# Sums of squares in a vision transformer's norm: the two channel halves added by TensorE instead of POOL, with a new order of the front

## The chip, the cores and the metric

One core of one Trainium2 chip. The metric is the device time of one execution in microseconds, median of several.

## What is computed

The reference takes 64 images of 3 x 96 x 96, cuts them into 36 patches of 16 x 16, and embeds each patch in 256 channels; with a class token that makes T = 37 tokens an image, 2368 in all. Then come an attention layer whose mask is a gate that accumulates over the tokens, a layer norm, a soft mixture of 64 experts, and another layer norm. The change touches the norm at the head of the attention layer, and the order of everything around it:

```python
norm = jnp.clip(jnp.linalg.norm(x, axis=-1, keepdims=True), 1e-12)
xn = x / norm * d ** 0.5 * gamma
a = xn @ W_a + b_a                     # gates: (re, im) per head and channel
mag = jnp.sqrt(re * re + im * im)
cum_log_r = jnp.cumsum(jax.nn.log_sigmoid(mag), axis=2)
cum_theta = jnp.cumsum(theta, axis=2)
a_cum_real = jnp.exp(cum_log_r) * jnp.cos(cum_theta)
q = q * a_cum_real;  k = k * (1.0 / jnp.clip(a_cum_real, 1e-10))
out = causal(q @ k.T) @ v
```

All of this is done in float32, which TensorE does in two passes: a product shows as two records of the matmul and two weight loads.

## The kernel before

Channels lie on the 128 partitions, so the 256 channels are two halves (KD = 2), and the tokens run along the free dimension. Images go in four blocks of 10, 18, 18 and 18 (the first index of all steps below), so a block has 370 or 666 columns. Within a block the tokens come in two time halves (19 and 18 tokens; columns 190 and 180, or 342 and 324). Behind the gates the work goes in 22 groups of three images (111 tokens).

A block passes through these steps in the front, before the mixture of experts (which starts near 380 us):

- SP loads x by colour channel; POOL sorts each piece (patch_order, L466 to L472). TensorE turns it (turn_patches, L1280), ScalarE copies it from PSUM (patch_copy, L556; VectorE shares this for block 0).
- TensorE embeds (embed, L1295 to L1304: 12 records, 3.29 us for a block of 18 at the full clock) and VectorE adds the position (embed, L804 to L814).
- ScalarE squares both channel halves (norm_square, L566 to L571). POOL adds the two halves (norm_fold, L483 to L487), n_fold is raised. TensorE sums over the partitions with a matrix of ones (norm_sum, L1309 to L1317), one product for each half of the columns, into banks 6 and 7. VectorE takes the maximum with 1e-24 (norm_max, L816), ScalarE takes logarithm and exponential (norm_log, norm_exp), VectorE refines (norm_refine, three instructions, L826 to L828) and scales (norm_scale, two, L835), and ScalarE reorders by token (token_order, two, L587).
- TensorE forms the gates (gate, L1333, eight records a call) in PSUM banks 0 and 1; ScalarE copies each out (gate_copy, L611), and works through gate_squares, gate_log, gate_mag, gate_exp, gate_log1p, gate_scale and phasor_plane, with gate_square, gate_sum, phasor_re and phasor_im on VectorE between them.
- VectorE runs the scan over the 36 remaining tokens of a block, two instructions a step (scan_products L873, scan_sums L880). The scan of a time half is followed by inverse_clamp, inverse_log and inverse_exp (ScalarE), inverse_rest and inverse_step.
- TensorE forms queries and keys (query, L1350, 64 calls of four records), VectorE projects each out of PSUM (project, L914), with two banks in turn. Then by group: scores (L1375), masks (VectorE), values, attended (L1389), out_product (L1401 and L1406), out_stats (VectorE, three parts), out_rstd (POOL, L477), out_shift or out_norm.

Each engine runs its own list, written out by hand in the kernel, and waits on semaphores. An instruction that waits holds back all that is behind it in that list. A few places matter here. POOL's list before: patch_order(0, ·), patch_order(1, ·), patch_order(2, 0) and (2, 1), norm_fold(0), the rest of patch_order, then norm_fold(1) to (3), then out_rstd. TensorE's list before has all four embeddings of block 0, then seven turnings of block 1, norm_sum(0), five more turnings; and for the fourth sum `gate(1, 1, 2); gate(1, 1, 3); norm_sum(3); gate(2, 0, 0)` followed by query(0) to query(16) and scores(0). The wqkv weights are asked for by SP when all embeddings are done (h0_cls).

The waits of the sum and the gate that the prediction follows are:

```python
pe.wait_ge(n_fold, q + 1)                        # norm_sum
need(pe, g_ev, u - 1)                            # gate: the bank must have been copied
act.wait_ge(i_x, gates_of(q, h) + 1)             # inverse_log: VectorE's clamp
dve.wait_ge(c_pl, gates_of(q, h) + 1)            # first scan step of a time half: phasor_plane
```

## Time and profile before

| | us |
|---|---|
| median of 3 runs | 865.34 (862.4 to 869.26) |
| profiled execution, device time | 864.77 |
| its span, first to last instruction | 863.1 |
| between the two | 1.7 |
| TensorE busy in the span | 816.5 (95%) |
| VectorE busy | 702.8 (81%) |
| ScalarE busy | 346.3 (40%) |
| POOL busy | 236.2 (27%) |
| granted TensorE clock, mean | 0.990 |

PE is TensorE's matmul, PEld its weight load, DVE VectorE, ACT ScalarE, POOL GpSimd, SP the DMA queue's issuer. Rows of the order of time give the start, the duration, the instruction, and in brackets the idle time of the engine before it and what ended that. Matmul records overlap at their ends, so a group of them lasts a little longer than the distance to the next group. The granted clock is a share of 2.4 GHz.

### The profile page before, as it was taken

The numbers are of one execution on the slowest core, as the hardware profiler recorded it, in microseconds if no ns is written. First come the engines' busy times: TensorE is split into PE (matmuls) and PEld (weight loads), VectorE is DVE, ScalarE is ACT, GpSimd is POOL, SyncE is SP. The second block draws the span as 40 slices with busy tenths as digits, with TensorE's granted clock in tenths as the row PEclk, the third lists the DMA queues.
The fourth block names the chain that finished last, engine by engine and source line by source line (L and its number), as shares of the span: only waits on it lengthen the run. The fifth ranks groups of instructions, "written<-read, shape, count | busy, mean of one in ns | idle before, by whom it ended". The sixth has DMA issues, their size and how long they took to land.

```text
span 863.1 us, 11256 instructions
## 1 busy us (share of the span) xinstructions
PE 816.5 (95%) x4154; PEld 577.8 (67%) x4154; DVE 702.8 (81%) x1159; ACT 346.3 (40%) x526; POOL 236.2 (27%) x185
## 2 busy tenths in 40 slices
PE   6899969998999999989999998999998899999997
PEld 5787647565666666755666664666655488888886
DVE  1339879998999996368999998999999699989882
ACT  2468684973863223344222332433332422222221
POOL 4320020001010210012222222222224356466561
PEclk9899979999999999999999999999999999999999
DMA  6610020000000032123544531153545633434400
GB/s 192 158 70 1 1 97 2 1 6 11 3 12 12 12 114 73 36 77 117 177 135 158 145 99 49 73 168 125 177 164 171 241 132 120 155 110 134 141 13 22
DMA packets 46204, 79.92 MB, mean 93 GB/s; under 512 B 6329, under 2 KB 34503, under 8 KB 46151
## 3 DMA queue, kind: packets, MB, share of 16 engines
q1 hardware_dynamic: 46151, 79.21, 27.9%
q8 instruction: 34, 0.56, 0.3%
q14 instruction: 19, 0.16, 0.1%
HBM read 54.43 MB, written 24.77 MB: 92 GB/s over the span
## 4 chain that ended last, share of the span: by engine, by line
PE 66%; DVE 18%; issue 8%; DMA 3%; POOL 3%; ACT 1%; SPq 1%; POOLq 0%; DVEq 0%; ACTq 0%
PE PS L1453 14%; PE PS L1441 13%; DVE arena L1068 8%; PE PS L1333 7%; PE PS L1350 7%; PE PS L1304 6%; PE PS L1406 4%; PE PS L1364 4%; PE PS L1375 2%; PE PS L1389 2%; PE PS L1291 1%; DMA arena<-lg_scratch 1%; POOL arena L530 1%; DMA arena<-in_L_tok_b_dram 1%; PE PS L1475 1%
## 5 line engine op out<-in xcount | busy, mean ns | idle before, releaser
L1441 PE MATMUL PS<-arena 128*128 128x512 f32 x304 | 140.6, 596 | 6.1 <-DVE arena L990 5.4
L1453 PE MATMUL PS<-arena 128*128 128x256 f32 x608 | 141.0, 381 | 0.0
L1453 PEld LDWEIGHTS PS<-arena 128*128 128x128 f32 x608 | 113.6, 189 | 33.9 <-issue 19.9
L1494 PE MATMUL PS<-arena 128*128 128x256 f32 x608 | 134.7, 378 | 0.0
L512 POOL TENSOR_TENSOR arena<-arena 128x1024 f32<-128x1024 f32 x38 | 72.2, 1901 | 201.2 <-DVE arena L997 196.7
L1494 PEld LDWEIGHTS PS<-arena 128*128 128x128 f32 x608 | 113.5, 189 | 15.9
L689 ACT ACTIVATE arena<-arena 128x1024 f32<-128x1024 f32 x38 | 40.2, 1058 | 170.9 <-DVE arena L983 170.9
L1441 PEld LDWEIGHTS PS<-arena 128*128 128x128 f32 x304 | 55.7, 189 | 59.1 <-issue 47.9
L526 POOL TENSOR_TENSOR arena<-arena 128x1024 f32<-128x1024 f32 x38 | 90.3, 2398 | 13.5 <-DVE arena L1075 13.5
L716 ACT ACTIVATE arena<-PS 128x512 f32<-128x512 f32 x76 | 40.9, 596 | 128.5 <-PE PS L1485 128.5
L477 POOL TENSOR_TENSOR arena<-arena 111x1 f32<-111x1 f32 (+1 forms) x22 | 19.2, 872 | 228.8 <-DVE arena L951 228.8
L1350 PE MATMUL PS<-arena 128*128 128x324 f32 (+3 forms) x256 | 71.0, 422 | 0.1
L1333 PE MATMUL PS<-arena 128*128 128x324 f32 (+3 forms) x256 | 70.1, 421 | 0.9 <-ACT arena L611 0.5
L1068 DVE TENSOR_REDUCE arena<-arena 128x64 f32<-128x2048 f32 x18 | 67.7, 3762 | 0.9 <-DMA arena<-lg_scratch 0.9
L972 DVE TENSOR_REDUCE arena<-PS 128x16 f32<-128x512 f32 x76 | 49.6, 668 | 17.0 <-PE PS L1441 16.7
L873 DVE TENSOR_TENSOR arena<-arena 128x288 f32<-128x288 f32 (+1 forms) x144 | 60.7, 422 | 3.0
L1333 PEld LDWEIGHTS PS<-arena 128*128 128x128 f32 x256 | 47.9, 199 | 19.1 <-ACT arena L611 1.4
L1350 PEld LDWEIGHTS PS<-arena 128*128 128x128 f32 x256 | 43.9, 188 | 22.4 <-issue 4.6
L1304 PE MATMUL PS<-arena 128*128 128x324 f32 (+1 forms) x192 | 52.7, 431 | 0.9 <-ACT arena L564 0.9
L914 DVE SCALAR_TENSOR_TENSOR arena<-PS,arena 128x342 f32<-128x342 f32 (+3 forms) x64 | 45.8, 736 | 6.8 <-PE PS L1350 5.5
L1251 DVE TENSOR_SCALAR arena<-arena 128x256 f32<-128x256 f32 x19 | 40.4, 2127 | 12.6 <-POOL arena L530 12.6
L990 DVE TENSOR_TENSOR arena<-PS,arena 128x1024 f32<-128x1024 f32 x38 | 46.5, 1223 | 1.3
(137 smaller groups left out, 1243.3 us busy)
## 6 DMA issues: line engine op xcount, KB each, us to landing
lg_scratch<-arena SPq DMA_DIRECT2D x38, 512.0 KB, 3.0
arena<-lg_scratch SPq DMA_DIRECT2D x19, 1024.0 KB, 5.6
arena<-in_L_ffn_expert_w_dram SPq DMA_DIRECT2D x32, 512.0 KB, 5.5
arena<-in_x_dram SPq DMA_DIRECT2D x9, 648.0 KB
h_scratch<-arena SPq DMA_DIRECT2D x21, 111.0 KB
out_dram<-arena SPq DMA_DIRECT2D x18, 128.0 KB, 1.8
arena<-in_L_ffn_phi_w_dram SPq DMA_DIRECT2D x1, 2048.0 KB, 9.9
arena<-in_L_ffn_expert_b_dram SPq DMA_DIRECT2D x4, 512.0 KB, 6.5
```

Source lines behind the costliest of these rows:

```text
L512: g_.tensor_tensor(dn[n % 2].rearrange("p (n s) -> p n s", s=SL), dl[n % 3].rearrange("p (n s) -> p n s", s=SL), ssum[n % 2].unsqueeze(2). ...
L526: g_.tensor_tensor(part, part, weight[t % 2][:, h].unsqueeze(1).to_broadcast([NP, HE, SL]), ALU.mult).then_inc(f_cn, 1)
L873: v.tensor_tensor(four, last, by, ALU.mult).then_inc(sc_step, 1)
L972: v.tensor_reduce(smx[:, s * part:(s + 1) * part], lg_of(n)[:, s * part:(s + 1) * part], AX.X, ALU.max).then_inc(m_max, 1)
L990: v.tensor_tensor(lgs[n % 2].rearrange("p (n s) -> p n s", s=SL), lg_of(n), mxn[:, half, t].unsqueeze(1).to_broadcast([NP, HE, SL]), ALU.s ...
L1068: v.tensor_reduce(part_sum[par], lc[t % LB].rearrange("p (h n s) -> p h s n", h=2, s=SL), AX.X, ALU.add).then_inc(f_sum, 1)
L1304: ins = t_.matmul(PS[:, 4 + j % 2, 0:n], tokWT[:, kc, e * NP:(e + 1) * NP], patchT(q)[:, kc, half * PH:(half + 1) * PH, :].rearrange("p w ...
L1333: ins = t_.matmul(PS[:, u % 2, 0:(t1 - t0) * b], wa[:, k, c * 2 * NP + p:(c + 1) * 2 * NP:2], half_of(q, k, h), start=k == 0, stop=k == KD ...
L1350: ins = t_.matmul(PS[:, 2 + u % 2, 0:(t1 - t0) * b], wqkv[:, k, at:at + NP], half_of(q, k, h), start=k == 0, stop=k == KD - 1)
L1441: ins = t_.matmul(bank, h1T[:, t, k], phiT[:, k, cols], start=k == 0, stop=k == KD - 1)
L1453: ins = t_.matmul(PS[:, 4 + b, (j % 2) * D:(j % 2 + 1) * D], dn[n % 2][:, j * NP:(j + 1) * NP], h1[:, t, :], start=False, stop=False, skip ...
L1494: ins = t_.matmul(PS[:, 6 + t % 2, 0:D], ct[t % 2][:, s], yt[:, s], start=s == 0, stop=s == SC - 1)
```

## The change

norm_fold, its semaphore and its four calls on POOL are gone. norm_sum waits for the square itself (n_sq) and makes two products for each half of the columns, one a channel half, accumulated in PSUM: four products a block instead of two. The lists of TensorE, VectorE and ScalarE for the front are written anew; the calls in them are the same, each as often as before. POOL's list is the old one without norm_fold. The front of the diff, cut:

```diff
-            def norm_fold(q):
-                n = T * BS[q]
-                pool.wait_ge(n_sq, q + 1)
-                one, two = arena[:, nsq_at:nsq_at + n], arena[:, nsq_at + n:nsq_at + 2 * n]
-                g_.tensor_tensor(one, one, two, ALU.add).then_inc(n_fold, 1)
...
-            patch_order(2, 0); patch_order(2, 1); norm_fold(0)
-            for kc in range(2, 6):
+            for kc in range(6):
                 patch_order(2, kc)
             for kc in range(6):
                 patch_order(3, kc)
-            for i in range(1, 4):
-                norm_fold(i)
...
             def norm_sum(q):
                 n = T * BS[q] // 2
                 pe.wait_ge(s_const, 5)
-                pe.wait_ge(n_fold, q + 1)
+                pe.wait_ge(n_sq, q + 1)
                 need(pe, n_mx, q)
                 for a in range(2):
-                    at = nsq_at + a * n
-                    ins = t_.matmul(PS[:, 6 + a, 0:n], ones, arena[:, at:at + n], start=True, stop=True)
+                    for k in range(KD):
+                        at = nsq_at + k * T * BS[q] + a * n
+                        ins = t_.matmul(PS[:, 6 + a, 0:n], ones, arena[:, at:at + n], start=k == 0, stop=k == KD - 1)
                 ins.then_inc(n_mm, 1)
```

The new list of ScalarE, up to block 2's gates:

```diff
+            patch_copy(0, 10)
+            for u in range(10):
+                patch_copy(1, u)
+            norm_square(0); patch_copy(1, 10); patch_copy(1, 11); patch_copy(2, 0); patch_copy(2, 1); norm_log(0)
+            norm_exp(0); patch_copy(2, 2); patch_copy(2, 3); token_order(0)
...
+            gate_log(0, 0); norm_log(1); gate_mag(0, 0); norm_exp(1); gate_exp(0, 0); patch_copy(3, 2)
+            patch_copy(3, 3); gate_log1p(0, 0); gate_copy(0, 1, 1); gate_scale(0, 0); token_order(1); patch_copy(3, 4)
+            patch_copy(3, 5); phasor_plane(0, 0); gate_copy(0, 1, 2); residual_bias(1, 0); residual_bias(1, 1)
...
+            norm_exp(2); gate_log1p(1, 0); gate_copy(1, 1, 1); token_order(2); inverse_log(0, 1); gate_copy(1, 1, 2)
+            inverse_exp(0, 1); gate_scale(1, 0); gate_copy(1, 1, 3); norm_square(3); gate_squares(1, 1)
```

VectorE's, the places that the prediction names:

```diff
+            norm_max(1); gate_square(0, 0); embed(2, 0); norm_refine(1); gate_sum(0, 0); norm_scale(1, 0)
+            norm_scale(1, 1); phasor_re(0, 0); phasor_im(0, 0); embed(2, 1)
+            for t in range(1, 4):
                 scan(0, t)
...
+            scan_products(0, 35); embed(3, 2); scan_sums(0, 35); norm_refine(2); scan_products(0, 36)
+            norm_scale(2, 0); scan_sums(0, 36); norm_scale(2, 1); inverse_clamp(0, 1); embed(3, 3); gate_sum(1, 0)
+            inverse_rest(0, 1); inverse_step(0, 1); phasor_re(1, 0); phasor_im(1, 0); gate_square(1, 1)
+            scan_products(1, 1); norm_max(3); scan_sums(1, 1); project(0); scan_products(1, 2); project(1)
...
+            scan_products(2, 2); out_stats(1, (2,)); project(26); scan_sums(2, 2); project(27); inverse_rest(1, 1)
```

TensorE's, up to the first scores:

```diff
+            turn_patches(1, 0); turn_patches(1, 1); embed(0, 0); turn_patches(1, 2); turn_patches(1, 3); embed(0, 1)
+            turn_patches(1, 4); turn_patches(1, 5); embed(0, 2); turn_patches(1, 6); turn_patches(1, 7); embed(0, 3)
+            for u in range(8, 12):
                 turn_patches(1, u)
...
+            norm_sum(0); turn_patches(2, 0); turn_patches(2, 1); embed(1, 0); turn_patches(2, 2); turn_patches(2, 3)
...
+            embed(3, 1); gate(1, 1, 0); norm_sum(2); embed(3, 2); gate(1, 1, 1); embed(3, 3); gate(1, 1, 2)
+            gate(1, 1, 3); gate(2, 0, 0); norm_sum(3)
             for u in range(17):
                 query(u)
-            scores(0); query(17)
+            scores(0)
```

In the lists before, the places that answer to these are: VectorE `norm_max(1)`, then scan(0, 1) to (0, 5), gate_square(0, 1), norm_refine(1), norm_scale(1, ·) after the seventh step's start, embed(2, 1); `gate_square(1, 1); norm_max(3)`, scan(1, 1) to (1, 4), project(0), with gate_sum(1, 1) before project(15); out_stats(1, (2,)) behind inverse_rest(1, 1).

## Rows read from the trace of the kernel before

**Rows 1.** Page, part 4: the chain that ended last, by engine.

```profile
PE 66%; DVE 18%; issue 8%; DMA 3%; POOL 3%; ACT 1%; SPq 1%; POOLq 0%; DVEq 0%; ACTq 0%
```

**Rows 2.** Stretches of the front (busy us and count by engine; clock, DMA).

```profile
core 0: us, PE busy (x) PEld busy (x) DVE busy (x) ACT busy (x) POOL busy (x), PEclk, DMA share, GB/s
60.00:116.00 56.00, 55.65 (x237) 39.99 (x235) 49.07 (x110) 44.97 (x67) 3.58 (x3) 1.00 0.01 2
116.00:130.00 14.00, 6.47 (x16) 4.14 (x16) 9.88 (x14) 12.56 (x13) 5.58 (x1) 0.63 0.39 145
...
300.00:345.00 45.00, 45.00 (x253) 29.78 (x253) 37.22 (x79) 11.34 (x18) 7.38 (x12) 1.00 0.28 88
```

**Rows 3.** Chain of waits in the front (start us, us, what).

```profile
28.00 2.01 issue
...
32.62 1.16 PE PS L1316 x4
...
116.15 7.53 issue
123.69 2.56 PE PS L1316 x4
```

**Rows 4.** The same columns as rows 2, for two stretches at the lower clock.

```profile
33.10:39.90 6.80, 6.69 (x28) 4.95 (x27) 3.13 (x5) 3.83 (x9) 2.18 (x3) 0.50 0.46 87
118.40:128.60 10.20, 4.91 (x9) 3.14 (x10) 6.18 (x8) 8.96 (x9) 5.18 (x1) 0.50 0.35 136
```

**Rows 5.** Order of time, POOL: three of the four additions.

```profile
31.64 0.84 POOL L487 TENSOR_TENSOR arena<-arena 128x370 f32<-128x370 f32 x1
...
90.47 1.36 POOL L487 TENSOR_TENSOR arena<-arena 128x666 f32<-128x666 f32 x1 [24.81 <-ACT arena L571]
118.00 5.58 POOL L487 TENSOR_TENSOR arena<-arena 128x666 f32<-128x666 f32 x1 [26.17 <-ACT arena L571]
```

**Rows 6.** Order of time, VectorE, beside the addition at 90.47.

```profile
89.91 0.24 DVE L880 TENSOR_TENSOR arena<-arena 128x80 f32<-128x80 f32 x1
...
90.65 1.28 DVE L880 TENSOR_TENSOR arena<-arena 128x80 f32<-128x80 f32 x1
```

**Rows 7.** Order of time, TensorE, from the third sum to the first scores.

```profile
107.24 1.28 PE L1316 MATMUL PS<-arena 128*128 128x333 f32 x4
...
111.63 4.53 PE L1333 MATMUL PS<-arena 128*128 128x324 f32 x16
...
126.04 3.75 PE L1333 MATMUL PS<-arena 128*128 128x342 f32 x8
129.63 13.75 PE L1350 MATMUL PS<-arena 128*128 128x190 f32 x68
143.67 1.03 PE L1375 MATMUL PS<-arena 64*111 64x111 f32 x16 [0.30 <-DVE arena L914]
```

**Rows 8.** Order of time, VectorE, 68 to 134.

```profile
68.80 0.32 DVE L873 TENSOR_TENSOR arena<-arena 128x160 f32<-128x160 f32 x1
...
74.99 0.85 DVE L827 SCALAR_TENSOR_TENSOR arena<-arena 128x666 f32<-128x666 f32 x1
...
76.80 1.73 DVE L835 SCALAR_TENSOR_TENSOR arena<-arena 128x666 f32<-128x666 f32 x2
...
126.28 0.85 DVE L820 TENSOR_SCALAR arena<-PS 128x666 f32<-128x666 f32 x1 [3.92 <-PE PS L1316]
...
130.48 0.56 DVE L914 SCALAR_TENSOR_TENSOR arena<-PS,arena 128x190 f32<-128x190 f32 x1
...
132.04 0.56 DVE L914 SCALAR_TENSOR_TENSOR arena<-PS,arena 128x190 f32<-128x190 f32 x1
```

**Rows 9.** Group, 0 to 390: ScalarE's token order (busy us, mean ns, idle before).

```profile
L587 ACT ACTIVATE arena<-arena 128x666 f32<-128x666 f32 x6 | 7.9, 1377 | 0.0
```

**Rows 10.** Order of time, ScalarE: the fourth square.

```profile
116.62 1.30 ACT L571 ACTIVATE arena<-arena 128x1332 f32<-128x1332 f32 x1
```

**Rows 11.** Order of time, TensorE: its longest idle stretch behind 130.

```profile
201.93 0.44 PE L1401 MATMUL PS<-arena 128*111 128x128 f32 x2 [3.60 <-ACT arena L672]
```

343 lines of the change are left out of this document (158 added, 185 removed).

## The prediction, made before the change was run

> **What bounds the kernel now.** I read the page's chain first, then the chain in order of time, then the stretches, then the order of time on each engine around the four sums. The reader is to see that TensorE holds the chain for 66% of the span [rows 1], and that in the front it is busy nearly without a break (55.65 of 56 us from 60 to 116, 45 of 45 from 300 to 345), while VectorE has 49 and 37 us of work in the same stretches [rows 2]. Two places of the front stand out. At 28.00 TensorE's chain has 2.01 us in which nothing is released, and the first sum runs at 32.62 [rows 3]. At 116.15 there are 7.53 us of waiting, ended by the fourth sum at 123.69 [rows 3]; VectorE waits 3.92 us for that sum and takes its maximum at 126.28 [rows 8]. Both holes are followed by a stretch at half the granted clock, 1.2 instead of 2.4 GHz: 33.1 to 39.9 and 118.4 to 128.6 [rows 4]. The fourth sum is late because POOL's addition, issued when the square ends (116.62 + 1.30) [rows 10], took 5.58 us, where the third took 1.36 [rows 5].
>
> Everything is inside the front, which ends near 380. What lies behind it is untouched and starts when the front ends.
>
> **The change part by part.** The sum is made against the profiled execution: 864.77 us, span 863.1, 0.57 below the median shown (865.34).
>
> *Two more products a half.* At the full clock a sum of two products over 333 columns, in four records, takes TensorE 1.28 us with the overlap of its end; at the pace of the gates (4.53 us for 16 records of 324 columns, 0.28 each) four records are 1.12 net [rows 7]. The first block has 185 of 333 columns, so 0.6 net. Added: 0.6 + 3 x 1.12 = 4.0 us of TensorE. As TensorE waits at the fourth sum for 7.53 us, and afterwards runs at VectorE's pace (17 queries in 13.75 us, below), I let these 4.0 lie beside other work; without that cover they cost 4.0.
>
> *Four additions on POOL.* They take 0.84, 1.36, 1.36 and 5.58 us [rows 5], without the second, which is as long as the third. The first three are not late for anything that I can find except the first, which ends at 32.48 just before its sum. While the third ran, a scan addition on VectorE, 0.24 us just before (89.91), took 1.28 [rows 5, 6]: 1.0 us comes back to VectorE. The fourth: TensorE could start the sum at 117.95 instead of 123.69.
>
> This is also what the Trainium skill says ("SBUF — State Buffer", on the engine ports): the port pair of VectorE and GpSimd is an exclusive lock, and the later of the two waits for the whole instruction. By that rule an addition behind an unbroken run of VectorE waits till the run ends, so an addition sent away returns at most its own 1.36 us to VectorE and the whole wait to whoever reads the sum. The trace agrees.
>
> *The start, 16.9 to 38.4.* In the kernel before the four embeddings of block 0 come first and the turning of block 1's patches behind them, with holes between copies. In the new order they alternate. The work is the same, and x for block 1 is sorted early enough. I step through TensorE's list: four embeddings and eight turnings end near 30.4, four turnings near 32.4, the square follows the copy of the tenth, the sum runs from about 33.3 to 34.5, and embedding (1,0) begins at 35.1 instead of 38.4. TensorE is 3.3 us ahead, and with the hole gone I expect the stretch at half clock after 33.1 to go as well (bounds: 0 to 3.4 us, half of its 6.8 [rows 4]; I take 3.3, which contains it).
>
> *From there to the fourth maximum, VectorE and ScalarE decide.* VectorE began the scan at 68.80 [rows 8]. Now norm_refine(1) (3 x 0.85), norm_scale(1, ·) (1.73) and embed(2,1) (0.6) stand ahead of it: 4.9 us that used to run inside it (at 74.99 and 76.80) [rows 8]. The scan also needs phasor_plane(0,0), which ScalarE now issues behind norm_exp(1), two patch copies that wait for TensorE, gate_log1p, gate_scale, token_order(1) (2 x 1.38 [rows 9]) and two more patch copies. Stepping through the two lists I get 74.3 for the first scan step: 5.5 later with 4.9 done, so 0.6 lost. From 68.80 to 126.28 are 57.5 us; less 3.92 (the wait), less 4.9 (moved ahead), less 1.0 (port), less about 0.9 of small waits, plus 0.46 (one scan product moved ahead of the maximum) gives 47.2, so 121.5 without new waits. I find new ones: gate_square(0,1) for ScalarE's squares 0.6; inverse_rest(0,1), as inverse_log(0,1) now stands behind token_order(2), 1.5; gate_square(1,1), as its squares stand behind the fourth norm_square, 1.3; small ones 0.9. Together 4.3: maximum at 125.8, against 126.28. With the 0.46 VectorE is 0.9 ahead. The bounds of these waits are 0 and 7 us. TensorE meanwhile waits too: gate_copy(1,1,2) is behind token_order(2) and inverse_log(0,1), so the bank of gate(1,1,3) comes free about 2 us late, and gate(2,0,0) and the fourth sum end near 124.1. Queued behind that copy are inverse_exp(0,1), gate_scale(1,0), gate_copy(1,1,3) and the fourth norm_square.
>
> *Queries.* Before, VectorE had four scan steps and later a gate_sum among its first sixteen projections; a projection with its half step takes 0.78 (130.48 to 132.04 for two [rows 8]). Now the projections start at once, with two queries waiting: 126.9 + 16 x 0.78 = 139.4, scores(0) at 139.6 instead of 143.67 [rows 7]. The three scan steps and the gate_sum (3.9 us) come later; VectorE has room for them, since from 300 on it is busy only 37 of 45 us [rows 2].
>
> *The rest, 144 to 380.* The same instructions, in an order of equal kind. TensorE is the bound (45 of 45 [rows 2]); its longest hole is 3.60 us, when out_product(2) waited for ScalarE, that waited for out_stats(1) [rows 11]. The new list has out_stats(1)'s three parts a few instructions earlier. I take 0 for all of this stretch; bounds are 3.6 gained and 4.1 given back.
>
> Sum: scores(0) comes 143.67 − 139.6 = 4.1 us earlier and TensorE carries that to the end: 864.77 − 4.1 = 860.7 us.
>
> **The rivals.**
>
> *A second gain.* The 3.60 us hole closes, and ScalarE's lists fit as meant, so that 3.0 of my 4.3 us of new waits don't occur: 864.77 − 4.1 − 3.6 − 3.0 = 854.1. For it: the hole's cause is moved in the right direction. Against: these holes come from three engines in step, and new ones can open.
>
> *Given back.* The sixteen early projections only displace VectorE's scan, and what counts at the end is VectorE's 0.9: 863.9. For it: VectorE is busy 49 of 56 us before 116 [rows 2] and each scores needs a whole block's scan. Against: it has 7.8 us free of 45 late in the front. In this case the POOL addition was no bound at all: its wait is replaced by waits for ScalarE's copies.
>
> *Slower: the clock falls.* Place: from gate(1,1,3), about 114, through the queries to about 137. TensorE waits there some 2 us for a copy, then about 1, then from the second query to the first projection about 2. The page's two low stretches both followed holes [rows 3, 4]. If the clock goes to half at about 116, gate(1,1,3), gate(2,0,0) and the sum take twice their 2.3 + 2.3 + 2.24 us; the last two and part of the first stand on the way to the maximum, 4.5 us. A query is then 1.3 instead of 0.65 us (four records of 190 columns at 0.283 x 190/324 [rows 7]), above the 0.78 of a projection; for the eight queries that 10.2 us hold this is 8 x 0.52 = 4.2. 864.77 − 4.1 + 4.5 + 4.2 = 869.4. It decides from 4.1 us of low-clock loss on. The Trainium skill has the rule ("TensorE: Matmul & The Clock Gate", Part 1): the gate's rate follows how busy TensorE recently was, half when idle. It speaks against a list that leaves TensorE half idle. Against the rival here: before, the clock was whole from 128.6 on although the queries ran at VectorE's pace.
>
> **How the numbers follow.** Forecast 0.50 (855 to 865 by its own bounds), second gain 0.22, given back 0.18, slower 0.10. The predicted time is the forecast's 860.7. The range of 852 to 869 takes in the second gain with 2 us beyond and the slower case nearly whole. A measurement of this kernel tells about 1%, 8.7 us, from no change. Faster by over 1% (below 856.7) is most of the second gain and a tail of the forecast: 0.23. Slower by over 1% (above 874) needs the slower case with more holes, or a place that my stepping through the lists has missed: 0.07. Within 1%: 0.70.
>
> **What would show it.** No hole of several us before the fourth sum, whose eight records take 2.2 us at the full clock; no low stretch near 33 to 40; embedding (1,0) near 35; first scan step near 74; fourth maximum near 126; scores(0) near 140; last output product about 4 us earlier than before. VectorE's 0.24 us instruction no longer at 1.28. If the fourth maximum comes near 118, my new waits were wrong and the gain is larger; if the granted clock is 0.5 between 114 and 137, the slower case holds; if scores(0) is early but the end is not, the gain was given back between 144 and 340.

## The result, and the profile after

| | before | changed |
|---|---|---|
| median of 7 runs, us | 864.68 (861.22 to 869.26) | 857.05 (854.65 to 858.61) |
| profiled execution, us | 864.77 | 855.38 |
| its span | 863.1 | 853.7 |
| granted clock, mean | 0.990 | 0.996 |

The ratio is 0.9921, with a 95% interval of 0.9899 to 0.9943: 0.8% faster, 7.6 us by the medians, where 4.1 were forecast. The two profiled executions lie 9.4 us apart, more than the medians; why is said below.

From the page of the changed kernel: busy time by engine, the granted clock in 40 slices, and the chain by engine, which answers to [rows 1]:

```profile
span 853.7 us, 11284 instructions
...
PE 816.3 (96%) x4170; PEld 577.8 (68%) x4170; DVE 699.3 (82%) x1159; ACT 343.9 (40%) x526; POOL 225.0 (26%) x181
...
PEclk9999999999999999999999999999999999999999
...
PE 61%; DVE 23%; issue 8%; DMA 3%; ACT 2%; POOL 2%; SPq 0%; DVEq 0%; POOLq 0%; ACTq 0%
```

TensorE's busy time is the same as before (816.5 us), although it makes 4 us of products more at the full clock: the front of before had 17 us at half clock in its profile [rows 4], and this one has none of these (it has 3.4 us at 184.1, further down). VectorE's share of the chain rose from 18% to 23%: the part before the fourth maximum is now its work.

The stretches, with the columns of rows 2. 33 to 40 and 118.4 to 128.6 answer to [rows 4], the other three to [rows 2]:

```profile
33.00:40.00 7.00, 7.00 (x33) 5.18 (x32) 5.49 (x12) 3.16 (x6) 2.45 (x3) 1.00 0.62 129
118.40:128.60 10.20, 8.98 (x48) 7.03 (x47) 9.60 (x27) 7.31 (x8) 0.00 (x0) 1.00 0.00 1
60.00:116.00 56.00, 54.05 (x224) 38.68 (x223) 49.87 (x111) 46.65 (x69) 0.00 (x0) 1.00 0.11 38
116.00:130.00 14.00, 12.78 (x65) 9.90 (x64) 12.52 (x32) 9.71 (x10) 0.00 (x0) 1.00 0.01 2
300.00:345.00 45.00, 45.00 (x305) 31.03 (x306) 32.50 (x69) 11.52 (x20) 5.79 (x11) 1.00 0.20 63
```

From 116 to 130 TensorE is busy 12.78 us, where it was 6.47 [rows 2]: the queries now run where it waited for the fourth sum. From 60 to 116 it is busy 1.6 us less than before.

TensorE in order of time, which answers to [rows 3, 7]:

```profile
30.28 1.49 PE L1305 MATMUL PS<-arena 128*128 128x185 f32 x8 [0.29 <-ACT arena L562]
...
32.17 3.46 PE L1292 MATMUL PS<-arena 128*128 128x324 f32 x12
...
51.84 2.48 PE L1305 MATMUL PS<-arena 128*128 128x333 f32 x8
...
110.35 2.46 PE L1322 MATMUL PS<-arena 128*128 128x324 f32 x8 [1.06 <-ACT arena L602]
113.11 2.58 PE L1322 MATMUL PS<-arena 128*128 128x342 f32 x8 [0.30 <-ACT arena L602]
115.52 2.40 PE L1305 MATMUL PS<-arena 128*128 128x333 f32 x8
...
120.43 12.29 PE L1339 MATMUL PS<-arena 128*128 128x190 f32 x60 [1.22 <-DVE arena L906]
132.65 1.03 PE L1364 MATMUL PS<-arena 64*111 64x111 f32 x16
...
183.90 6.37 PE L1339 MATMUL PS<-arena 128*128 128x324 f32 x16 [1.74 <-DVE arena L906]
...
192.94 2.45 PE L1339 MATMUL PS<-arena 128*128 128x324 f32 x8 [0.71 <-DVE arena L906]
196.03 1.39 PE L1339 MATMUL PS<-arena 128*128 128x342 f32 x4 [0.64 <-DVE arena L906]
197.35 1.03 PE L1364 MATMUL PS<-arena 64*111 64x111 f32 x16
```

The reader is to see: the first sum at 30.28 instead of 32.62, embedding (1,0) behind it and one pair of turned patches at 32.17 instead of 38.17, the fourth sum of eight records at 115.52 with no wait instead of 123.69 behind 7.53 us, and scores(0) at 132.65 instead of 143.67. The waits for a bank (L602, gate_copy) are 1.06 and 0.30 us. Behind 180 three waits for VectorE's projections (L906) stand where [rows 11] had one of 3.60.

VectorE in order of time, which answers to [rows 5, 6, 8]:

```profile
70.17 0.33 DVE L865 TENSOR_TENSOR arena<-arena 128x160 f32<-128x160 f32 x1 [1.08 <-ACT arena L637]
...
111.43 0.91 DVE L884 TENSOR_TENSOR arena<-arena 128x720 f32<-128x720 f32 x1 [1.46 <-ACT arena L645]
...
117.06 1.51 DVE L836 SCALAR_TENSOR_TENSOR arena<-arena 128x1296 f32<-128x1296 f32 x1 [0.78 <-ACT arena L613]
...
118.85 0.85 DVE L812 TENSOR_SCALAR arena<-PS 128x666 f32<-128x666 f32 x1
...
119.83 0.55 DVE L906 SCALAR_TENSOR_TENSOR arena<-PS,arena 128x190 f32<-128x190 f32 x1
```

The scan begins at 70.17 (before 68.80). VectorE waits 1.46 us for inverse_exp (L645) and 0.78 for the squares (L613), and takes the fourth maximum at 118.85 without any wait for the sum (before 126.28 behind 3.92). The 0.24 us addition that had stretched to 1.28 [rows 6] is 0.23 or 0.24 in all its 36 places.

One table carries the rest of this document. It gives, for each kernel that ran, five instants of its profiled execution in us from the span's start: VectorE's first scan step, its fourth maximum, the first record of scores(0) and of scores(4) (the fifth group), and the DMA that stores the last of the front's output (h_scratch, on the chain near 370 to 382); then the span, the median, and the ratio with its interval. Stretches at half clock are given as the view shows them, with their start and length, without those behind 400.

| kernel | scan | 4th max | scores(0) | scores(4) | front's end | span | median | ratio (95%) | half clock before 400 |
|---|---|---|---|---|---|---|---|---|---|
| before | 68.80 | 126.28 | 143.67 | 207.49 | 380.01 | 863.1 | 864.68 | 1 | 33.1 (6.8), 118.4 (10.2) |
| changed | 70.17 | 118.85 | 132.65 | 197.35 | 369.60 | 853.7 | 857.05 | 0.9921 (0.9899 to 0.9943) | 184.1 (3.4) |
| e1 | 67.78 | 122.39 | 140.07 | 206.82 | 379.35 | 863.6 | 864.45 | 1.0004 (0.9989 to 1.0018) | 197.5 (6.8) |
| e4 | 68.26 | 121.75 | 140.66 | 207.26 | 379.76 | 864.3 | 863.04 | 0.9995 (0.9972 to 1.0017) | 30.5 (10.2), 122.7 (3.4), 197.8 (6.8) |
| e13 | 65.27 | 118.75 | 137.74 | 204.38 | 376.90 | 861.8 | 863.61 | 0.9989 (0.9973 to 1.0004) | 116.4 (6.8), 194.9 (6.8) |
| e5 | 68.86 | 123.47 | 142.61 | 209.34 | 381.97 | 866.2 | 867.60 | 1.0031 (1.0014 to 1.0048) | 12.2 (10.2), 39.5 (3.4), 124.9 (3.4), 200.0 (6.8) |
| e9 | 64.31 | 121.80 | 138.98 | 200.91 | 373.44 | 857.9 | 861.32 | 0.9970 (0.9951 to 0.9989) | 115.5 (6.8) |
| e8 | 67.42 | 122.05 | 139.73 | 201.65 | not on the chain | 858.9 | 861.11 | 0.9956 (0.9935 to 0.9976) | 12.6 (10.2), 377.8 (3.4) |
| e2 | 73.39 | 123.48 | 138.19 | 201.22 | 373.47 | 858.8 | 861.38 | 0.9974 (0.9957 to 0.9991) | 54.7 (3.4), 123.0 (3.4) |
| e6 | 73.05 | 121.70 | 135.51 | 198.54 | 370.80 | 855.2 | 857.83 | 0.9929 (0.9908 to 0.9951) | none |
| e12 | 70.81 | 121.75 | 135.54 | 198.59 | 370.86 | 856.0 | 857.96 | 0.9932 (0.9915 to 0.9949) | 113.2 (3.4) |
| e11 | 68.78 | 118.53 | 133.72 | 198.41 | 370.64 | 855.5 | 856.82 | 0.9915 (0.9899 to 0.9932) | 110.0, 120.2, 185.1 (3.4 each) |
| e3 | 73.78 | 125.73 | 139.54 | 204.20 | 376.46 | 861.5 | 863.24 | 0.9986 (0.9969 to 1.0003) | 190.9 (3.4) |
| e10 | 70.68 | 119.35 | 133.16 | 198.50 | 374.27 | 861.3 | 860.01 | 0.9944 (0.9926 to 0.9962) | 184.4 (3.4), 201.5 (3.4) |

Read by differences it says much. From scores(4) to the front's end all kernels but e8 (no row) and e10 take 172.2 to 172.6 us: whatever TensorE gains by scores(4) it carries to the front's end. So the change is made before 208, and splits into three stretches: up to the maximum, from there to scores(0), and from scores(0) to scores(4). Behind the front's end the profiles differ again: before needs 483.1 us to the end of its span, the changed kernel 484.1, the others 484.2 to 485.3 and e10 487.0. The kernel before has no stretch at half clock there in its one profile, and all others have at least one of 3.4 us between 524 and 658. The medians are the measure of the whole; the instants tell where it comes from.

### The profile page after: what moved, and what is told of

It reads as the page before. It is cut to its first block, busy times and chain, and to the rows that moved or that the text cites. A ratio compares the mean times of both kernels' runs of the same rounds, so it can differ in the third digit from the quotient of the medians.

```text
span 853.7 us, 11284 instructions
## 1 busy us (share of the span) xinstructions
PE 816.3 (96%) x4170; PEld 577.8 (68%) x4170; DVE 699.3 (82%) x1159; ACT 343.9 (40%) x526; POOL 225.0 (26%) x181
## 4 chain that ended last, share of the span: by engine, by line
PE 61%; DVE 23%; issue 8%; DMA 3%; ACT 2%; POOL 2%; SPq 0%; DVEq 0%; POOLq 0%; ACTq 0%
PE PS L1442 14%; PE PS L1430 13%; DVE arena L1060 8%; PE PS L1339 7%; PE PS L1322 5%; PE PS L1395 4%; PE PS L1353 4%; PE PS L1292 3%; PE PS L1364 2%; PE PS L1378 2%; DVE arena L865 1%; POOL arena L521 1%; DMA arena<-lg_scratch 1%; DVE arena L872 1%; PE PS L1464 1%
## 5 line engine op out<-in xcount | busy, mean ns | idle before, releaser
L477 POOL TENSOR_TENSOR arena<-arena 111x1 f32<-111x1 f32 (+1 forms) x22 | 15.8, 716 | 286.3 <-DVE arena L943 286.3
L964 DVE TENSOR_REDUCE arena<-PS 128x16 f32<-128x512 f32 x76 | 49.7, 667 | 17.9 <-PE PS L1430 17.7
L865 DVE TENSOR_TENSOR arena<-arena 128x288 f32<-128x288 f32 (+1 forms) x144 | 60.8, 422 | 4.1 <-ACT arena L637 1.1
L906 DVE SCALAR_TENSOR_TENSOR arena<-PS,arena 128x342 f32<-128x342 f32 (+3 forms) x64 | 45.9, 736 | 7.1 <-PE PS L1339 4.3
L1292 PE MATMUL PS<-arena 128*128 128x324 f32 (+1 forms) x192 | 50.7, 414 | 0.6 <-ACT arena L555 0.6
L1239 DVE TENSOR_SCALAR arena<-arena 128x256 f32<-128x256 f32 x19 | 40.4, 2127 | 12.6 <-POOL arena L521 12.6
```

The lines of the kernel that those rows point to most:

```text
L865: v.tensor_tensor(four, last, by, ALU.mult).then_inc(sc_step, 1)
L964: v.tensor_reduce(smx[:, s * part:(s + 1) * part], lg_of(n)[:, s * part:(s + 1) * part], AX.X, ALU.max).then_inc(m_max, 1)
L1292: ins = t_.matmul(PS[:, 4 + j % 2, 0:n], tokWT[:, kc, e * NP:(e + 1) * NP], patchT(q)[:, kc, half * PH:(half + 1) * PH, :].rearrange("p w ...
```

## Two parts that pay only together

**e1 and e4: the addition gone, the lists as before.** e1 takes the new norm_sum and POOL's list without norm_fold into the kernel before; e4 does so for the fourth sum alone.

```diff
-            patch_order(2, 0); patch_order(2, 1); norm_fold(0)
...
-            for i in range(1, 4):
-                norm_fold(i)
...
-                pe.wait_ge(n_fold, q + 1)
+                pe.wait_ge(n_sq, q + 1)
```

> The lists of before, but the sums as in the changed kernel: four products a block, no addition on POOL. Theory 1, the lists make most of the gain: the fourth sum starts at 118 instead of 123.7, VectorE takes the fourth maximum at about 122 instead of 126.3, since its own work before it ends at 122.4, and the time falls by 3 to 4 us against the kernel before (ratio 0.996). The addition's other three wins are given back by the two extra products. Theory 2, POOL's late addition makes the gain: all of it is seen here, 7 us or more (ratio 0.992), also through the low clock stretch that goes with the hole.

> The lists of before, and only the fourth block's sum made by four products, the other three added on POOL as before. Theory 1: what the addition alone costs is the fourth one's wait, so this is as fast as or up to 1.5 us faster than the kernel with all four additions gone and the old lists, 3 to 4 us under the kernel before. Rival: each addition costs through the port pair (1.0 us of VectorE at the third, more at the others), then this kernel gains 1 to 2 us less than that one.

Both ran as fast as the kernel before (table), although VectorE's wait of 3.92 us for the fourth sum is gone and scores(0) came 3.6 and 3.0 us earlier than in the profile of before. That profile began slowly (e9 below), so this is not all the edit's: from the first scan step to scores(0) it is 74.87 us before and 74.67 in e9, which keeps the additions, 72.29 in e1 and 72.40 in e4, so 2.3 to 2.6 us. In e1's profile the lead ends at the wait that the forecast had noted as TensorE's longest [rows 11]. TensorE in order of time, and the window behind the wait:

```profile
198.29 0.74 PE L1393 MATMUL PS<-arena 128*111 128x128 f32 x2 [3.60 <-ACT arena L663]
198.82 3.62 PE L1398 MATMUL PS<-arena 128*111 128x256 f32 x10
```

```profile
197.50:204.30 6.80, 6.01 (x16) 4.63 (x17) 2.36 (x4) 1.82 (x2) 0.00 (x0) 0.50 0.05 17
```

The wait of 3.60 us for out_shift (L663) is the same, but behind it the clock is 0.50 for 6.8 us, and ten records of out_product take 3.62 us; they take 1.90 in the changed kernel's other calls. From scores(0) to scores(4) e1 takes 66.75 us where the kernel before took 63.82. All four profiles with this wait and without the fourth addition (e1, e4, e13, e5) have the low stretch (66.6 to 66.8); the one profile of before has the wait and not the stretch.

**e8 and e9: that wait closed.** e9 is the kernel before with one line of VectorE's list changed, e8 is e1 with the same line:

```diff
-            project(26); scan_sums(2, 2); out_stats(1, (1,)); project(27); inverse_rest(1, 1); out_stats(1, (2,))
+            out_stats(1, (1,)); project(26); out_stats(1, (2,)); scan_sums(2, 2); project(27); inverse_rest(1, 1)
```

> The lists of before without POOL's addition (as e1), and the three parts of out_stats(1) moved up: the second ahead of project(26), the third ahead of project(27) and inverse_rest(1,1), as the new lists nearly have it. Theory 1: e1 was 3.6 us ahead at scores(0) and lost it in the 3.60 us hole of TensorE before the third output product and the 6.8 us at half clock right behind it (scores(4) at 206.8 against 207.5). With the statistics 2 us earlier the hole shrinks to under 1.6 us and the low stretch goes: 4 to 7 us faster than before, ratio 0.992 to 0.995. Theory 2: other waits behind it hold the end, as e1's; ratio 0.998 to 1.001.

> The kernel before with that one move of out_stats(1) alone, POOL's additions kept. Theory 1: the hole of 3.60 us shrinks to under 1.6 us, 2 to 3 us faster than before, ratio 0.996 to 0.998; together with e1's 0 this makes e8 more than the sum of both. Theory 2: no change, as VectorE is behind TensorE there and the wait moves to the next projection.

TensorE in e9, in order of time:

```profile
196.26 2.45 PE L1350 MATMUL PS<-arena 128*128 128x324 f32 x8 [0.70 <-DVE arena L914]
199.59 1.39 PE L1350 MATMUL PS<-arena 128*128 128x342 f32 x4 [0.87 <-DVE arena L914]
200.91 1.04 PE L1375 MATMUL PS<-arena 64*111 64x111 f32 x16
```

The wait of 3.60 is gone, waits of 0.70 and 0.87 for projections remain, and there is no low stretch. Scores(0) to scores(4) takes 61.93 and 61.92 us, 1.9 less than before and 4.8 less than e1. By the medians the line is worth 3.4 us with the addition (864.68 to 861.32; by the ratio, 0.9970, it is 2.6) and 3.3 without (864.45 to 861.11). Removing the addition is worth 0.0 (e1 against the kernel before measured beside it, 864.46) and 0.2 (e9 to e8): nothing that can be told from zero. So the wait at out_product(2) is not the only reason that the removal pays nothing, for in e8 it is closed: e8 gains 2.4 us between first scan step and scores(0) (72.31 against 74.67) and pays some 1.7 for the added products of the first two sums ahead of the scan.

That e9's maximum came at 121.80 and not at 126.28 is not its edit, which acts behind it. Its start had no low stretch at 33, and its embeddings of block 0 took 9.18 us where before's took 10.48; its scan began 4.5 us earlier and all up to the maximum moved by that, with the same wait of 3.92. Up to out_stats(1) e9 is the kernel before, so 4.5 us of what the profiles of before and changed differ by at the maximum can come and go between runs of the same instructions. It is the likely reason that the profiles differ by 9.4 and the medians by 7.6; only one profile of before exists, so that is not shown.

**e13: the additions gone at no price for TensorE.** e1 with two products in place of four; it leaves the second channel half out of the norm.

```diff
-                    for k in range(KD):
-                        at = nsq_at + k * T * BS[q] + a * n
-                        ins = t_.matmul(PS[:, 6 + a, 0:n], ones, arena[:, at:at + n], start=k == 0, stop=k == KD - 1)
+                    at = nsq_at + a * n
+                    ins = t_.matmul(PS[:, 6 + a, 0:n], ones, arena[:, at:at + n], start=True, stop=True)
```

> The lists of before, no addition and two products a block: the second channel half is left out of the norm. It is the gain that is to be had from the additions on POOL alone. Theory 1: it gains the 3.9 us of VectorE's wait, the first sum's, and the port's 1.0 us, and pays nothing on TensorE, and the 3.60 us hole at 198 stays: 3 to 5 us faster than before, ratio 0.994 to 0.997, and e1's ratio of 1.000 is this gain less the products. Rival: e1's gain was lost in the hole and its low clock alone, then this kernel too is at 0.998 to 1.001.

The maximum comes at 118.75. From first scan step to maximum: 57.48 us before and 57.49 in e9, 54.61 in e1, 53.48 in e13. So in the old lists the additions cost VectorE 4.0 us (57.48 − 53.48), about the 3.92 of the wait; the third sum's two more products take 1.1 of it back. e4, which keeps the first three additions, takes 53.49: on this way only the fourth one counts. Its third addition still stretches a 0.24 us instruction of VectorE to 1.28, but without it VectorE only waits longer for TensorE's embedding. VectorE in order of time, before and then e1 (e13 waits 2.00 too):

```profile
94.22 0.73 DVE L812 TENSOR_TENSOR arena<-PS,arena 128x324 f32<-128x324 f32 x1 [0.95 <-PE PS L1304]
```

```profile
93.22 0.73 DVE L803 TENSOR_TENSOR arena<-PS,arena 128x324 f32<-128x324 f32 x1 [2.00 <-PE PS L1295]
```

The first two sums' products take more: embedding (1,0) starts at 33.65 in e9 and 35.85 in e8, and of these 2.2 us, 0.6 are the first sum (0.86 and 1.44 us), the rest the later and slower start of that run. e13 has the wait of 3.61 us and 6.8 us at half clock behind it as e1 has, and 6.8 us at half clock from 116.4 besides. Its front ends 2.45 us ahead of e1's; by the medians it is 0.8 ahead, and its ratio of 0.9989 (0.9973 to 1.0004) is no measurable gain. So the additions were worth at most 0.3% in the old lists with the wait at out_product(2), even with no product put in their place; with that wait closed this was not run.

**e2: the new lists, the additions kept.** The changed kernel with norm_fold on POOL, the second one ahead of patch_order(3, 5), and two products a block.

```diff
+            patch_order(2, 0); patch_order(2, 1); norm_fold(0)
...
+            norm_fold(1); patch_order(3, 5)
+            for i in range(2, 4):
+                norm_fold(i)
...
-                pe.wait_ge(n_sq, q + 1)
+                pe.wait_ge(n_fold, q + 1)
```

> The new lists, but with the addition on POOL and two products a block, as before (POOL's second addition ahead of its last sorted piece, since the new list needs it there). Theory 1: the fourth addition is again stretched by VectorE, to some 3 us, the fourth sum ends about 1 us later than in the changed kernel, the first sum 1.5 us later as it sits behind the sorting of block 2, and TensorE saves 4 us that it did not need; 0 to 2 us slower than the changed kernel (ratio to before 0.991 to 0.994). Theory 2: as slow as the kernel before, ratio 0.998 to 1.001.

It is 3.1 us faster than the kernel before measured beside it (864.46 and 861.38; ratio 0.9974), and 4.3 us slower than the changed kernel; the intervals of the two ratios don't meet. POOL, then TensorE in order of time:

```profile
53.04 1.36 POOL L487 TENSOR_TENSOR arena<-arena 128x666 f32<-128x666 f32 x1
...
86.60 1.36 POOL L487 TENSOR_TENSOR arena<-arena 128x666 f32<-128x666 f32 x1 [26.49 <-ACT arena L572]
119.08 2.75 POOL L487 TENSOR_TENSOR arena<-arena 128x666 f32<-128x666 f32 x1 [31.12 <-ACT arena L572]
```

```profile
31.38 0.86 PE L1314 MATMUL PS<-arena 128*128 128x185 f32 x4 [1.21 <-POOL arena L487]
...
54.50 2.34 PE L1314 MATMUL PS<-arena 128*128 128x333 f32 x4 [2.13 <-issue]
...
114.69 2.46 PE L1331 MATMUL PS<-arena 128*128 128x324 f32 x8 [2.27 <-ACT arena L612]
...
121.92 1.51 PE L1314 MATMUL PS<-arena 128*128 128x333 f32 x4 [1.92 <-issue]
```

The new TensorE list puts the sum directly behind the square, with nothing between to cover an addition. So three sums wait, 1.21 + 2.13 + 1.92 us, and behind the second and the fourth the clock is at 0.5 for 3.4 us. Of the 2.13, some 0.8 are this run's own list on POOL: the square was done at 52.21 and POOL sorted a piece first. Whether a better place for norm_fold(1) would win that back was not run. In the changed kernel the same sums follow their squares without a wait, or with 0.29. The fourth maximum is 4.6 us later than in the changed kernel, scores(0) 5.5, scores(4) 3.9, and the median 4.3. The parts, in the profiles: the scan begins 3.2 later, with the second sum and its low stretch ahead of it; from there to the maximum it is 1.4 more, as VectorE's busy time is 1.3 more beside the additions; the low stretch at 123 adds 0.9; and 1.7 come back, since e2 has no low stretch near 184. The late fourth addition itself does not hold VectorE up: it takes the maximum without a wait.

Set out as four cells, all with the wait at out_product(2) closed, the medians are:

| | addition on POOL | products on TensorE |
|---|---|---|
| old lists | 861.32 (e9) | 861.11 (e8) |
| new lists | 861.38 (e2) | 857.05 (changed) |

Neither the new order nor the removed addition moves the time alone; together they give 4.3 us against e9 (4.1 against e8; the fastest of the three other cells' runs is 859.48, the slowest of the changed kernel's seven 858.61). By the ratios to the kernel before, measured beside each, the changed kernel is 3.0 to 4.6 us ahead of the three, and its interval of 0.9899 to 0.9943 overlaps a little with e8's of 0.9935 to 0.9976. The other 3.4 of the 7.6 us are the moved out_stats, which the old lists could have had as well; what that line is worth in the new lists was not run. This is the account of the gain.

Why the parts need each other is read from the profiles and not from a run of its own. The chain from 60 to 119 us by line, before and then changed (the view cuts the second row off):

```profile
by line: PE PS L1304 47.3%; PE PS L1333 36.2%; issue 12.8%; PE PS L1291 5.7%; PE PS L1316 3.8%; ACT arena L587 2.3%
```

```profile
by line: DVE arena L865 19.4%; DVE arena L872 13.4%; issue 7.6%; DVE arena L804 6.8%; ACT arena L578 6.6%; DVE arena L836 6.2%; ACT arena L633 3.5%; DVE arena L819 2.9%; DVE arena L820 2.9%; DVE arena L840 2.9%; DVE arena L818 2.5%; ACT are
```

In the old lists it is TensorE's (embeddings L1304, gates L1333), and in e8 and e13 as well: more products lengthen it, and what VectorE is spared beside an addition turns into waiting for TensorE. In the new lists it is mostly VectorE's (scan L865 and L872), in e2 too: there the additions cost VectorE's time and hold up the sums that stand directly behind their squares.

## The parts of the new lists

**e6 and e5: the start.** e6 has TensorE's and ScalarE's old order up to block 1's turnings and the new lists behind; e5 has the new order there and the old lists behind.

```diff
-            turn_patches(1, 0); turn_patches(1, 1); embed(0, 0); turn_patches(1, 2); turn_patches(1, 3); embed(0, 1)
-            turn_patches(1, 4); turn_patches(1, 5); embed(0, 2); turn_patches(1, 6); turn_patches(1, 7); embed(0, 3)
...
+            for j in range(4):
+                embed(0, j)
+            for u in range(7):
+                turn_patches(1, u)
```

> The changed kernel, but the start of the lists as before: TensorE embeds all of block 0 ahead of turning block 1, first sum after seven turnings, ScalarE's copies to match. Theory 1: embedding (1,0) starts about 6 us later than the 32.2 of the changed kernel, with the low clock stretch near 33 to 40, and VectorE's scan begins 3 to 5 us later than 70.2; 3 to 5 us slower than the changed kernel, ratio to before 0.995 to 0.998. Rival: VectorE catches up since TensorE has slack afterwards, less than 1 us is lost.

> No addition on POOL, the new start of TensorE's and ScalarE's lists (block 1 turned between the embeddings of block 0) and the old lists from there on. Against e1 it shows the start alone; e6 showed it worth 0.8 us in the median and 2.9 us at scores(0) with the new rest. Theory 1: TensorE is 2 to 3 us ahead at embedding (1,0), scores(0) comes 1 to 3 us earlier than e1's 140.1, and the end moves by 0 to 2 us, the hole at 195 staying; ratio to before 0.997 to 0.999. Rival: the new start is what closes the front, ratio 0.993 or less.

In e6 the first sum runs at 30.33, as in the changed kernel (30.28), but the last five turnings of block 1 stand behind it with holes of 0.30 and 0.26 between, and embedding (1,0) starts at 35.05 instead of 32.17. These 2.9 us reach the scan (73.05 against 70.17), the maximum and scores(0) undiminished. Then the changed kernel's profile loses 1.7 us to a low stretch at 184 that e6's has not, and the medians differ by 0.8, inside their intervals. So the start is certain at scores(0), and its worth at the end is not settled.

e5 is 0.3% slower than before, the only one that is. ScalarE and TensorE, in order of time:

```profile
38.78 1.61 ACT L578 ACTIVATE arena<-arena 128x370 f32<-128x370 f32 x2 [3.70 <-DVE arena L826]
```

```profile
39.78 2.61 PE L1325 MATMUL PS<-arena 128*128 128x190 f32 x7 [2.89 <-ACT arena L578]
```

ScalarE's token_order(0) waits 3.70 us for VectorE's scaling (L826), and the first gate waits 2.89 for token_order(0). The old list has only one embedding between the first sum and this gate; the changed one has two, and its gate starts without a wait. The clock falls at 39.5. It also has the wait at out_product(2), now with 3.61 us and 6.8 at half clock. And e5's profile has half clock from 12.2 to 22.5, which is no part of the edit; how much of the 0.3% that makes is open.

**e10: the three waits behind 180.** The changed kernel waits 1.74 + 0.71 + 0.64 us for projections. e10 puts gate_square(2, 1) and gate_sum(2, 1) behind these projections, and in ScalarE's list what waits for them behind out_shift(1):

```diff
-            scan_products(1, 34); gate_square(2, 1); scan_sums(1, 34); scan(1, 35); scan(1, 36); out_stats(1, (0,))
+            scan(1, 34); scan(1, 35); scan(1, 36); out_stats(1, (0,))
...
-            scan_products(2, 2); out_stats(1, (2,)); project(26); scan_sums(2, 2); project(27); inverse_rest(1, 1)
+            scan_products(2, 2); out_stats(1, (2,)); project(26); scan_sums(2, 2); project(27); gate_square(2, 1); inverse_rest(1, 1)
...
-            gate_sum(2, 1); project(30); project(31); scan_sums(2, 4); out_stats(2, (0,)); phasor_re(2, 1)
+            project(30); project(31); gate_sum(2, 1); scan_sums(2, 4); out_stats(2, (0,)); phasor_re(2, 1)
```

> The changed kernel, with gate_square(2,1) moved from ahead of scan step 35 of block 1 to behind project(27), gate_sum(2,1) to behind project(31), and ScalarE's inverse and out_shift(1) ahead of gate_log(2,1). In the changed kernel TensorE waits 1.74 us at 182 for project(24), stretches four queries from 183.9 to 190.1 with a low clock of 3.4 us, and waits 0.71 and 0.64 more. Theory 1: VectorE's projections are the bound there, so 3.0 us of gate work taken from ahead of project(31) bring scores(4) 2 to 3 us earlier and the time falls by 1 to 4 us against the changed kernel, ratio to before 0.987 to 0.991. Theory 2: the gate chain of ScalarE then holds the scan of block 2 or the gate copies, and nothing or less is left, ratio 0.991 to 0.995.

It is 3.0 us slower than the changed kernel (its fastest run 858.82, the changed kernel's slowest 858.61), though the intervals of the two ratios overlap. Its profile is of its slowest run, 863.06 against a median of 860.01, so the instants below show more than is lost as a rule. TensorE in order of time, then two windows with the columns of rows 2:

```profile
184.38 6.37 PE L1339 MATMUL PS<-arena 128*128 128x324 f32 x16 [1.73 <-DVE arena L906]
...
194.85 3.72 PE L1339 MATMUL PS<-arena 128*128 128x324 f32 x12 [2.14 <-DVE arena L906]
...
201.29 3.09 PE L1322 MATMUL PS<-arena 128*128 128x342 f32 x5 [1.76 <-ACT arena L602]
```

```profile
184.40:187.80 3.40, 3.40 (x7) 2.18 (x8) 2.09 (x7) 2.03 (x3) 0.82 (x2) 0.50 0.01 2
201.50:204.90 3.40, 3.40 (x7) 2.01 (x7) 3.40 (x8) 0.74 (x2) 1.26 (x1) 0.50 0.00 0
```

The first wait stays, the two small ones became one of 2.14, and ScalarE, which now waits for the late gate_sum, brings a new one of 1.76 at the next gates. Behind it comes a second low stretch, and from scores(4) to the front's end it takes 175.8 us instead of 172.2, which is the wait of 1.76 and half of the 3.4 us. The prediction said of such waits that "new ones can open"; here one was opened by hand.

## The price of the products

**e3: four more products a block.** Each sum is made twice over, eight products a block.

```diff
-                for a in range(2):
+                for a in (0, 1, 0, 1):
```

> The changed kernel with each of the four sums made twice into the same banks: eight products a block, 4 x 185 and 12 x 333 columns more, 1.2 + 3 x 2.2 = 7.9 us of TensorE at the full clock. Theory 1: they lie beside TensorE's waits for ScalarE's copies and for VectorE's projections; only the fourth sum's second half, 2.2 us, is on the way to the fourth maximum, which was taken 1 us after the sum: 1 to 3 us slower than the changed kernel. Rival: TensorE bounds the front up to the fourth sum, and all of the 7.9 us are seen: ratio to before about 1.001.

Added: the first sum took 2.75 instead of 1.49 us, the second 4.72 instead of 2.48, the other two 4.64 instead of 2.40, 8.0 us in all (1.26 + 3 x 2.24). The scan began 3.6 later, which is the first two (3.5); the maximum 6.9 later, for which VectorE now waits:

```profile
104.29 0.85 DVE L812 TENSOR_SCALAR arena<-PS 128x666 f32<-128x666 f32 x1 [1.76 <-PE PS L1305]
...
125.73 0.85 DVE L812 TENSOR_SCALAR arena<-PS 128x666 f32<-128x666 f32 x1 [1.27 <-PE PS L1305]
```

Scores(0), scores(4) and the front's end are 6.9 later, and the median 6.2. Of a second helping, then, nearly all is paid.

**e11: half the products.** The edit of e13 in the changed kernel (again without the second channel half in the norm).

> The changed kernel with two products a block and no addition anywhere: the squares of the second channel half are left out of the norm, everything else is computed. It prices the two extra products a block. Theory 1, after e3: TensorE bounds the front up to the fourth sum, so 3 to 4 us come off the changed kernel, ratio to before 0.987 to 0.989. Rival, the prediction's own: the 4.0 us lie beside waits, less than 1 us comes off, ratio about 0.991.

The scan began 1.4 us earlier, though the run's start was 0.4 later (first sum 30.64 instead of 30.28), so the first two sums' added products (0.6 + 1.1) had been on the way whole. But the median is 856.82, the changed kernel's 857.05 within its uncertainty. TensorE in order of time, then two windows:

```profile
108.89 6.45 PE L1321 MATMUL PS<-arena 128*128 128x324 f32 x16 [2.11 <-ACT arena L602]
...
120.11 13.68 PE L1338 MATMUL PS<-arena 128*128 128x190 f32 x60 [2.36 <-DVE arena L906]
```

```profile
110.00:113.40 3.40, 3.40 (x7) 2.06 (x7) 3.37 (x4) 2.37 (x4) 0.00 (x0) 0.50 1.00 408
120.20:123.60 3.40, 3.40 (x11) 3.40 (x12) 2.19 (x7) 3.40 (x5) 0.00 (x0) 0.50 0.00 0
```

TensorE arrives early at gate(1, 1, 2), waits 2.11 us for a copy where it had waited 1.06, and 2.36 for a projection where it had waited 1.22; both waits are followed by a stretch at half clock, and sixteen records of the gates take 6.45 us, which took 4.53 at the full clock [rows 7]. Scores(0) is 1.1 us later than in the changed kernel, with less to do. So the forecast's 4.0 us are free at the end, but not because they lie beside other work all along: in these profiles, what they cost before the scan would otherwise be spent at waits near 110 and 120 and the half clock behind them.

**e12: one addition back.** The changed kernel with the third block's addition on POOL and two products for it, as the third addition had not been late before.

```diff
+            n2 = T * BS[2]
+            pool.wait_ge(n_sq, 3)
+            one, two = arena[:, nsq_at:nsq_at + n2], arena[:, nsq_at + n2:nsq_at + 2 * n2]
+            g_.tensor_tensor(one, one, two, ALU.add).then_inc(n_fold, 1)
...
-                pe.wait_ge(n_sq, q + 1)
+                if q == 2:
+                    pe.wait_ge(n_fold, 1)
```

> The changed kernel with the third block's two halves added on POOL again, the others by TensorE. That square is done some 10 us ahead of its sum, so the addition is in time, and 1.1 us of TensorE are saved ahead of the fourth sum; the addition costs VectorE up to 1.0 us through the port. Theory 1, TensorE bounds there: 0 to 1.1 us faster than the changed kernel, ratio to before 0.990 to 0.992. Rival: VectorE's 1.0 us takes it back or more, ratio 0.992 to 0.994.

857.96 against 857.05, intervals of the ratio 0.9915 to 0.9949 and 0.9899 to 0.9943: no better. VectorE in order of time, beside the addition, which runs from 84.01 to 85.37:

```profile
84.05 2.08 DVE L848 TENSOR_TENSOR arena<-arena 128x720 f32<-128x720 f32 x1
```

The same instruction takes 0.90 us in the changed kernel. So the 1.0 to 1.2 us that an addition costs VectorE are lost here, where VectorE holds the chain. Its wait at gate(1, 1, 2) is 2.27 us, the clock falls at 113.2 as in e11, VectorE waits 1.92 instead of 0.78 for the squares, and the maximum is 2.9 later. None of the twelve kernels is measurably faster than the changed one.

## Why the prediction was right, and by how much not

The time lies inside the range and the sign is right. The gain is 7.6 us by the medians, where 4.1 was forecast. Point by point:

- **The fourth sum.** Its wait and its low stretch are gone, and VectorE doesn't wait for it; the next thing in VectorE's list sets the maximum, as said.
- **The queries.** Sixteen at 0.78 from the maximum to scores(0) were to take 13.8 us (125.8 to 139.6). It took 13.80 (118.85 to 132.65), and 13.8 in every kernel with the new lists and no low stretch there (e3, e6, e10, e12); with the old lists 17.2 to 17.7, and 18.9 to 19.1 in e4, e5 and e13, which have a low stretch in it. The 3.9 us of scan steps and gate_sum moved out of the projections never came back.
- **144 to 380: nothing.** Scores(0) to scores(4) takes 64.70 against 63.82, the rest 172.25 against 172.52. In the profile the 3.60 us wait was replaced by three of 3.1 in sum and a low stretch. In the medians the line of out_stats is worth 3.4 us in the old lists, which the forecast had as the "second gain" and gave 0.22; by them "I take 0 for all of this stretch" was too low by about that, nearly the whole 3.5 us by which the gain was missed. The two kinds of evidence differ, likely since, as in e1 and e9, which waits bring a low stretch is not the same in each run.
- **The port.** One VectorE addition no longer stretches to 1.28. The 1.0 us came back to VectorE only with the new lists: e12 loses it again, while in the old lists e4 and e13 need the same 53.5 us from scan to maximum. By the rule that the prediction quoted (the Trainium skill, "SBUF — State Buffer", on the engine ports) the later of the two waits for the other's whole instruction, and the prediction made of it that an addition waits until a run of VectorE ends. The trace agrees: in e2 the addition took 1.36 us at 53.04 and at 86.60, and 2.75 at 119.08, where VectorE's unbroken run ended at 120.60 and the addition 1.2 us later; before, the run ended at 122.37 and the 5.58 us at 123.58.

Two steps failed on the way to the fourth maximum:

- **"Embedding (1,0) begins at 35.1 … 3.3, which contains it."** It began at 32.17 (and at 38.17 before, which the forecast gave as 38.4). The forecast had the first sum at 33.3 and it ran at 30.28; from sum to embedding it had 1.8 us and these took 1.9. Nor is the start of the sum the order's doing: e6, with the old order, has it at 30.33. What the new order does is to take the turnings out from between the sum and embedding (1,0), 1.9 us instead of the 4.7 of e1, e6 and e8. The rest of the lead is luck of the profile before: e9, the same kernel up to there and with the additions, has the embedding at 33.65, 4.5 us earlier than before and ahead of e6's 35.05. So removing the addition moved nothing that shows here, and the forecast had taken the low stretch at 33 for something that the change removes. It put the scan's start at 74.3 where it was 70.17, 4.1 us too late, of which 2.9 are these.
- **"New ones: … together 4.3."** VectorE's waits between first scan step and maximum are 1.46 (forecast 1.5), 0.78 (forecast 1.3) and 0.38 in place of gate_square(0, 1)'s 0.6 and the small 0.9: 2.6 in all. The work between took 46.1 where the forecast had 47.2. The maximum comes 48.7 us behind the scan's start, forecast 51.5.

4.1 + 2.8 is 6.9 us, and 125.8 − 118.85 is 6.95: the whole of the miss at the maximum. The miss at the end is smaller, 3.5 us by the medians, likely since part of the profile's lead at that point varies with the start of the run. That the time still fell inside the range is partly luck: the sum counted on a gain at the start that varies from run to run, and left out the gain of the out_stats line.

A third step was right in its sum for another reason than it gave: **"I let these 4.0 lie beside other work."** e11 shows that the first 1.7 of them reach the scan whole; e3 shows that the next 8.0 would cost 6.2. Of the rivals, the fall of the clock did not take place in the changed kernel, but does between 110 and 127 in the profiles of e11, e12 and e2, behind waits of 1.9 to 2.4 us where the changed kernel has 1.06 and 1.22; e2's wait of 2.27 at gate(1, 1, 2) brought none. "Given back", as an end that does not follow an early scores(0), is what e1 shows and not the change, though in e1 it is a wait at out_product(2) and not the displaced scan that the rival named.

What stays open: why the wait of 3.60 us at out_product(2) is followed by half clock in four profiles of four without the fourth addition and not in the one with it; and how often each low stretch occurs in runs without a profile.

## What to carry to other kernels

Price a removed step by the order that stands around it, and by the engine that holds the chain there: in the old lists, where TensorE held it, the removal gave nothing that could be measured; in the new ones, where VectorE held it and the sums stand directly behind their squares, the same removal gave 4.3 us. Try an order and the step it was made for in all four combinations before crediting either. In a kernel whose TensorE is nearly always busy, count a wait like those here (1.7 us and more) with the low stretch that can follow it, and expect saved TensorE work ahead of such a wait to be spent in it. And before a lead of one profile is put down to a change, look at the same instants in a run whose instructions are the same up to there.

## What the runs showed of the hardware

Most stretches at 1.2 GHz between 16 and 380 us began in or right behind a wait of TensorE of 1.7 to 7.5 us, and they lasted 3.4, 6.8 or 10.2 us. Not all did: 33.1 in before, 30.5 in e4 and 377.8 in e8 came where the longest wait was 1.49, 0.68 and 0.72 us. The same wait did not always bring one: 1.74 us ahead of the same query between 184 and 191 did in the changed kernel, e3, e10 and e11, and not in e2, e6 and e12, and each such stretch cost 1.7 us, half its length, as TensorE was busy in it (64.7 against 63.0 us from scores(0) to scores(4)). In e11's profile, with less work for TensorE, there were two more of them. I had expected neither that nor that the first microseconds decide so much: the 48 records of block 0's embeddings took 9.16 to 10.55 us in kernels with the same list, which alone shifts the start by 1.4 us. For these the view's clock is no guide: e8, with 0.50 from 12.6 to 22.8, took 10.34, and e1, with 1.00, took 10.55; from 17 to 23 both ran 21 records.
